# A four-block model step on eight cores: mask read-back in two transfers, and three small pieces of work placed elsewhere

## What was changed

It does four things. The masks are read back in two transfers of half the size: the first where the one transfer was, the second once VectorE has made both blocks of `zF` (signal `ffn`); the masked products 0 and 1 wait for the first, 2 and 3 for the second. The turn of the second block of maxima is issued inside the first column scores, ahead of their last four matmuls, and no longer behind them. The second block of `zT` is copied out of PSUM by VectorE, between the quotients and the backward scans, and no longer by ScalarE. The centring of the value weights goes from behind the output projection to the place of two `keep_warm` matmuls, in front of the matmuls that wait for z2, and ScalarE's copy of its result goes behind the conversion of the last weights.

```diff
--- before.py
+++ after.py
@@ -304,8 +304,13 @@
             sp.dma_start(rows[:, P:2 * P], pairs[:]).then_inc(s["rows_out"], 16)
             sp.wait_ge(s["rows_out"], 32)
             sp.wait_ge(s["av_full"], len(GROUPS))
-            sp.dma_start(wmask[:].rearrange("p g t e -> p g (t e)"),
-                         bass.AP(rows.tensor, 0, [[2, P], [4 * P, H1 // 2], [1, 2 * P]])).then_inc(s["wmask"], 16)
+            half = H1 // 4
+            sp.dma_start(wmask[:, 0:half].rearrange("p g t e -> p g (t e)"),
+                         bass.AP(rows.tensor, 0, [[2, P], [4 * P, half], [1, 2 * P]])).then_inc(s["wmask"], 16)
+            sp.wait_ge(s["ffn"], NB)
+            sp.dma_start(wmask[:, half:2 * half].rearrange("p g t e -> p g (t e)"),
+                         bass.AP(rows.tensor, half * 4 * P,
+                                 [[2, P], [4 * P, half], [1, 2 * P]])).then_inc(s["wmask_odd"], 16)
 
             sp.wait_ge(s["out_ready"], 1)
             sp.dma_start(d["out"][:, 0], out[:, 0]).then_inc(s["out_left"], 16)
@@ -498,9 +503,8 @@
                 A.activation(zaug[:, n], bk(n)[:, 0:T], ACT.Copy).then_inc(s["zaug"], 1)
             act.wait_ge(s["den_max2"], 1)
             reciprocal(rec[:, 2], fwds[0][:, 1])
-            for kb in range(NB):
-                act.wait_ge(s["zT_full"], kb + 1)
-                A.activation(zT[:, kb], bk(kb)[:, 0:T], ACT.Copy).then_inc(s["zT"], 1)
+            act.wait_ge(s["zT_full"], 1)
+            A.activation(zT[:, 0], bk(0)[:, 0:T], ACT.Copy).then_inc(s["zT"], 1)
             load(SIGMOID_SET)
             for k in range(NB):
                 act.wait_ge(s["o_full"], k + 1)
@@ -515,8 +519,6 @@
                 link(A.activation(wr_back[:, k], mat("r1")[:, k], ACT.Identity, scale=col(MAA_COL["r"] + k), bias=0.0))
                 A.activation(mat("r1")[:, k], mat("r1")[:, k], ACT.Identity, scale=keep_r[:, k:k + 1],
                              bias=0.0).then_inc(s["wr"], 1)
-            act.wait_ge(s["wv_full"], 1)
-            A.activation(flat(wvc[:]), bk(4), ACT.Copy).then_inc(s["wvc"], 1)
             act.wait_ge(s["below"], 1)
             A.activation(sgp[:], below[:], ACT.Sigmoid)
             A.activation(sgn[:], below[:], ACT.Sigmoid, scale=-1.0).then_inc(s["router_sig"], 1)
@@ -537,6 +539,8 @@
             act.wait_ge(s["w_bits"], 1)
             A.activation(wbf[:].rearrange("p k o -> p (k o)"), w16[:].bitcast(F16), ACT.Copy,
                          scale=256.0).then_inc(s["wbf"], 1)
+            act.wait_ge(s["wv_full"], 1)
+            A.activation(flat(wvc[:]), bk(4), ACT.Copy).then_inc(s["wvc"], 1)
             act.wait_ge(s["r1_full"], 1)
             for e in range(GH):
                 last = A.activation(rm[:, 1, e], bk(1)[:, 0:OWN], ACT.Identity, scale=col(QUAD_COL + e), bias=0.0)
@@ -580,7 +584,7 @@
         def _(pe):
             mm = nc.tensor.matmul
 
-            def scores(dst, kind, kb, base, left, right, masked_at, order, ready):
+            def scores(dst, kind, kb, base, left, right, masked_at, order, ready, amid=lambda: None):
 
                 n = 2 * P if kind == "wide" else P
                 for g in order:
@@ -592,6 +596,8 @@
                 for b, (c, e) in enumerate(blocks):
                     for part in range(n // P):
                         at = slice(part * P, part * P + P)
+                        if b == len(blocks) - 1 and part == n // P - 1:
+                            amid()
                         for g in range(RG):
                             rows = slice(32 * g, 32 * g + 32)
                             last = mm(four(base + g, n)[:, b, at], left(rows, e, c), right(rows, e, c)[:, at],
@@ -649,13 +655,14 @@
                     last = nc.tensor.transpose(bk(TURN_BANK[kb])[:, t * P:(t + 1) * P], mx[:, t, kb], ident)
                 last.then_inc(s["mt_full"], 1)
 
-            def column_scores(u, order, ready):
+            def column_scores(u, order, ready, amid=lambda: None):
                 kind, kb, base = ST_UNITS[u]
                 keys = slice(0, P) if kind == "wide" else slice(P, T)
                 tokens = slice(0, T) if kind == "wide" else slice(P, T)
 
                 scores("st_full", kind, kb, base, lambda rows, e, c: ke[rows, e, c, keys],
-                       lambda rows, e, c: qe[rows, e, c, tokens], LATER_TURNED, order, ready)
+                       lambda rows, e, c: qe[rows, e, c, tokens], LATER_TURNED, order, ready,
+                       amid)
 
             def weighted_wide(n):
                 kb, rp = GROUPS[n]
@@ -733,8 +740,7 @@
                 if g == 0:
                     pe.wait_ge(s["max_in"], NB)
 
-            column_scores(0, (3, 1, 0, 2), turned_in)
-            turned_max(1)
+            column_scores(0, (3, 1, 0, 2), turned_in, lambda: turned_max(1))
             column_scores(1, (3, 2, 1, 0), turned_in_odd)
             column_scores(2, range(RG), lambda g: pe.wait_ge(s["probs"], g // 2 + 1))
 
@@ -763,20 +769,13 @@
 
             pe.wait_ge(s["in_o0"], 16)
             for k in range(NB):
-                pe.wait_ge(s["zT"], k + 1)
+                pe.wait_ge(s[("zT", "zT_odd")[k]], 1)
                 for o in range(NB):
                     last = mm(bk(SUM_BANK[o])[:, 0:T], mat("o0")[:, k, o * P:(o + 1) * P], zT[:, k],
                               start=False, stop=(k == NB - 1))
                     if k == NB - 1:
                         last.then_inc(s["o_full"], 1)
 
-            pe.wait_ge(s["in_rwkv"], 16)
-            pe.wait_ge(s["in_consts"], 16)
-            for k in range(NB):
-                for o in range(NB):
-                    last = mm(bk(4)[:, k * C + o * P:k * C + (o + 1) * P], mat("v1")[:, o, k * P:(k + 1) * P],
-                              const("centre"), start=True, stop=True)
-            last.then_inc(s["wv_full"], 1)
             pe.wait_ge(s["in_switch"], 16)
             for k in range(NB):
                 pe.wait_ge(s["z1"], k + 1)
@@ -815,7 +814,6 @@
                 n = (i + kb) % RG
                 return slice(32 * i, 32 * i + 32), slice(32 * n, 32 * n + 32)
 
-            pe.wait_ge(s["wvc"], 1)
             pe.wait_ge(s["bd1"], 1)
             for k in range(TOPK):
                 if k == 1:
@@ -864,7 +862,12 @@
 
             pe.wait_ge(s["in_offset"], 16)
             own = pe.value_load(offset[0:1, 0:1], min_val=0, max_val=OWN)
-            keep_warm(2, 4)
+            pe.wait_ge(s["in_consts"], 16)
+            for k in range(NB):
+                for o in range(NB):
+                    last = mm(bk(4)[:, k * C + o * P:k * C + (o + 1) * P], mat("v1")[:, o, k * P:(k + 1) * P],
+                              const("centre"), start=True, stop=True)
+            last.then_inc(s["wv_full"], 1)
             for k in range(NB):
                 pe.wait_ge(s["wr"], k + 1)
                 pe.wait_ge(s["z2"], k + 1)
@@ -1152,6 +1155,8 @@
 
             for k in range(NB):
                 quotient(1, k)
+            dve.wait_ge(s["zT_full"], NB)
+            V.tensor_copy(zT[:, 1], bk(1)[:, 0:T]).then_inc(s["zT_odd"], 1)
             scans(2, 0, True).then_inc(s["num_scans2"], 1)
             dve.wait_ge(s["ratio"], NB)
             for k in range(NB):
@@ -1257,7 +1262,7 @@
 
             def decay_scores(n):
                 dve.wait_ge(s["score_full"], n + 1)
-                dve.wait_ge(s["wmask"], 16)
+                dve.wait_ge(s[("wmask", "wmask_odd")[n // 2]], 16)
                 kb, rp = divmod(n, 2)
                 h = 16 * kb + 8 * rp
                 if n == 0:
```

## The computation

```
def _bi_wkv(r, k, v, w, u, time_emb):          # forward and backward scans over T
    ...
    num = nf + nb - ekv + euk * vf
    den = df + db - ek + euk
    base = sigmoid(r) * (num / maximum(den, 1e-08))
    return base * (0.8 + 0.2 * tf)

x = x + attn(cond(x, fside, fside, w, u, cond_512), Wq, Wk, Wv, Wo)      # 16 heads, causal softmax
x = x + ffn(cond2(x, fside, fside, ...), switch_w, ..., w1, w2, w3, b3)  # top 2 of 8 experts, then w3
x = x + decay_attn(cond(x, fside, fside, ...), time_decay, Wr, Wk, Wv, Wg, Wo, gamma, beta)
x = x + fp8_matmul(cond2(x, fside, fside, ...), weight, ...)
    # in decay_attn: att = rc @ kc * w_mat; y = att @ vc + rc @ state * wb; per head: (y - mean(y)) / sqrt(var + EPS)
```

## Where the time went without the edit

| what | value |
|---|---|
| time, median of 3 runs | 80.31 us (80.2 to 81.47) |
| time of the profiled execution, and its span on the slowest core (6) | 79.55 us, 76.9 us |
| span of cores 0 to 7 | 75.1, 74.8, 75.8, 74.8, 76.3, 75.3, 76.9, 76.4 us |
| mean granted TensorE clock of the cores | 0.983 to 0.996 |
| busy: PE, DVE, ACT, POOL | 63.8, 62.8, 48.0, 21.8 us |
| transfer of `wmask`, 2048 KB, issued at 35.38 us | lands after 16.4 us |
| idle time inside L837 on cores 4, 6, 7 that the chain names "issue" | 0.90, 1.45, 1.18 us; no such piece on the other five cores |
| next fetches of TensorE's instructions seen in the DMA view (one packet of queue 8 each) | about 55.3 and 63.4 us |
| first matmul of L873 starts (the one that needs z2) | 54.76 us |

### Profiler output for the unedited kernel

One profiled execution on the slowest core, in us unless ns is written; L12 is line 12 of the kernel. 1 busy time (PEld: TensorE's weight loads), 2 busy tenths in 40 slices (PEclk: granted clock), 3 DMA queues, 4 the chain that ended last, 5 costly groups with the idle time before them and its releaser, 6 DMA issues.

```text
span 76.9 us, 1858 instructions; the slowest of 8 cores (74.8 to 76.9 us)
## 1 busy us (share of the span) xinstructions
PE 63.8 (83%) x713; PEld 45.0 (58%) x713; DVE 62.8 (82%) x156; ACT 48.0 (62%) x103; POOL 21.8 (28%) x35
## 2 busy tenths in 40 slices
PE   4987877998899878999999899389699999878120
PEld 1326534886478456667796575057597897767010
DVE  0089999899999989997959978547899898966790
ACT  3276288059999855998599876702845069569300
POOL 7030000600799920009200003700000770491000
PEclk9999999999999999999999999999999999999996
DMA  0928999999997100000477967840000000000002
GB/s 5 192 81 187 239 288 292 343 335 333 309 310 272 61 13 0 0 0 0 80 73 136 173 111 173 199 155 0 9 0 0 0 0 9 0 0 0 4 0 68
DMA packets 4586, 8.55 MB, mean 111 GB/s; under 512 B 834, under 2 KB 3682, under 8 KB 4322
## 3 DMA queue, kind: packets, MB, share of 16 engines
q1 hardware_dynamic: 4000, 8.23, 40.3%
q10 hardware_dynamic: 578, 0.21, 1.8%
HBM read 8.29 MB, written 0.16 MB: 110 GB/s over the span
## 4 chain that ended last, share of the span: by engine, by line
PE 42%; DVE 36%; ACT 9%; issue 5%; DMA 4%; DVEq 1%
DVE fwd_odd L998 5%; DVE row_max L1079 5%; PE bank L597 4%; DMA lead<-in_lead 4%; PE bank L862 4%; ACT L400 3%; PE bank L762 3%; DVE fwd_even L998 3%; DVE row_max L1087 3%; DVE bwd_odd L996 3%; PE bank L891 3%; PE bank L873 3%; PE bank L664 2%; PE bank L856 2%; DVE bwd_even L996 2%
## 5 line engine op out<-in xcount | busy, mean ns | idle before, releaser
L400 ACT ACT_TABLE_LOAD x6 | 7.7, 1283 | 1.2 <-PEq L1402 1.2
L588 PE MATMUL bank<-consts_bf 128*128 128x256 bf16 (+1 forms) x24 | 5.0, 311 | 1.5 <-DVE q_heads L1095 1.0
L605 PE MATMUL bank<-still 128*128 128x512 bf16 x15 | 5.0, 492 | 1.1 <-POOL still L325 1.1
L996 DVE TENSOR_TENSOR_SCAN bwd_odd<-seq,numbers 128x255 f32<-128x255 f32 (+1 forms) x8 | 5.6, 719 | 0.0
L998 DVE TENSOR_TENSOR_SCAN fwd_even<-numbers,seq 128x256 f32<-128x256 f32 x8 | 5.3, 680 | 0.0
L1265 DVE TENSOR_TENSOR probs<-bank,wmask 128x1024 f32<-128x1024 f32 x4 | 4.8, 1218 | 0.6 <-PE bank L891 0.6
L996 DVE TENSOR_TENSOR_SCAN bwd_even<-seq,numbers 128x255 f32<-128x255 f32 x8 | 5.2, 670 | 0.0
L998 DVE TENSOR_TENSOR_SCAN fwd_odd<-numbers,seq 128x256 f32<-128x256 f32 (+1 forms) x8 | 5.1, 675 | 0.0
L456 ACT ACTIVATE probs<-bank 128x1024 f32<-128x1024 f32 x4 | 3.9, 1020 | 1.9 <-PE bank L597 1.9
L1079 DVE TENSOR_REDUCE row_max<-bank 128x4 f32<-128x1024 f32 x4 | 4.8, 1220 | 0.0
L635 PE MATMUL bank<-z,weights 128*128 128x256 f32 x16 | 3.9, 388 | 0.4 <-DVE z L1054 0.4
(11 more groups left out here) (251 smaller groups left out, 182.9 us busy)
## 6 DMA issues: line engine op xcount, KB each, us to landing
switch<-in_switch SPq DMA_DIRECT2D x1, 2048.0 KB, 15.2
wmask<-decay_rows SPq DMA_DIRECT2D x1, 2048.0 KB, 16.4
weights<-in_weights SPq DMA_DIRECT2D x1, 1280.0 KB, 18.0
weights<-in_weights SPq DMA_DIRECT2D x1, 768.0 KB, 7.0
weights<-in_weights SPq DMA_DIRECT2D x1, 512.0 KB, 10.0
consts<-in_consts SPq DMA_DIRECT2D x1, 470.5 KB, 8.4
fk<-in_fside SPq DMA_DIRECT2D x1, 256.0 KB, 3.0
x<-in_x SPq DMA_DIRECT2D x1, 256.0 KB, 3.9
```

What stands on the lines that cost most here:

```text
L400: A.add_instruction(mybir.InstLoadActFuncSet(name=nc.get_next_instruction_name(), act_func_set_id=which))
L588: mm(four(base + g, n)[:, :, masked_at[kind]], identb, (later if masked_at is LATER else later_turned).unsqueeze(1).to_broadcast([P, 512 / ...
L605: mm(bk(at), still[:, 0:P], still[:], start=True, stop=True)
L996: return V.tensor_tensor_scan(b, seq[:, m, k, 1:T][:, ::-1], decay.to_broadcast([P, T - 1]), 0.0, ALU.add, ALU.mult)
```

## Expected

The prediction took one chain of waits through TensorE, ScalarE and VectorE to bound the kernel. Its terms summed to 1.5 us less than 80.31, or 78.8 us; allowing for a slowest core without the stall, it took 78.9 us, range 78.3 to 80.0.

## Timing with the edit

Run time went down by 4.3%.

The kernel after takes 76.84 us (median of 76.63, 76.84 and 76.88), where the kernel before took 80.2 and 80.31 us: a ratio of 0.957, 95% interval 0.953 to 0.961, so 3.4 us less. Two further executions of each kernel (79.24 and 79.82 us after, 81.47 and 81.49 us before) belong to a slower state with a lower granted TensorE clock on some cores, and the ratios here are formed without such executions.

The account below looks back on a forecast made before the run.

Parts of the forecast that it names:

- the idle piece: Expert matmuls, cores 4, 6 and 7: 0.90 to 1.45 us read as TensorE out of instructions, its fetch behind mask packets.
- the first half of the masks: Mask read-back before the expert matmuls' stall: half the masks should land by about 45 us, leaving the fetch a free queue.
- The end of the stall: Expert matmuls: the slowest core loses its stall, then core 2, 1.1 us shorter than core 6, sets the end; worth 1.1 us.
- The second half of the masks: Moves from about 50 to 59 us, over the next fetch; no new stall expected, as TensorE has scores and two waits ahead.
- zT on VectorE: ScalarE drops a 0.38 us copy before the sigmoid's table load; VectorE's 0.42 us copy falls in waiting time; worth 0.3 us.
- The turn inside the column scores: The turn comes earlier, but VectorE is busy until about 28.0 us and shifted queries started at 28.12 us; worth 0.1 us.
- The centring before z2: Takes 1.05 us where two warming matmuls took 0.59 us, ending near 54.4 us, before the z2 matmuls; worth 0.

## Looking back

### Why the prediction was too small

**What made the kernel faster.** TensorE no longer runs out of instructions. In the kernel before, the fetch of its next 16,384 bytes was asked for just as a 2 MB transfer of masks began; on some cores the packet started only at 47.4 to 48.0 us in place of 35.6 to 36.2 us, and TensorE stood still in the middle of the expert matmuls for 0.90 to 1.45 us, and for up to 2.41 us in kernels with the same unbroken traffic. With the masks in two transfers and a pause between them, and nothing else changed, the kernel took 77.36 us in place of 79.71 us (ratio 0.970). With the masks in one transfer, but the same fetch asked for 78 instructions earlier, it took 77.38 us (0.969). With the two transfers issued back to back it took 80.11 us (1.005). The stall began behind the 9th of the 32 passes on each stalled core, and behind the 12th when three matmuls and their weight loads were left out ahead of it: a fixed place in the list of instructions. The full change took 76.84 us (0.957, interval 0.953 to 0.961), from 80.2 and 80.31 us; the forecast was 78.9 us, with a range of 78.3 to 80.0 us.

**The cause was right.** The forecast read the idle piece, which waited for no semaphore, as a fetch held up behind the masks' packets, and these kernels show it. It expected the first half of the masks to land by about 45 us and the fetch to be free by then: the half landed at 40.5 to 45.0 us, and the fetch started at 44.20 us at the latest. The page "Runtime: NRT & Kernel Launch" of the Trainium skill, section "Instruction fetch mechanics", has each engine fetch 256 instructions at a time over a DMA queue of its own; the packets of 16,384 bytes agree.

**The size of that term was wrong, and this is the step that failed.** The end of the stall was put at 1.1 us, the distance from the slowest core to the longest core without a stall, in one execution. With the two transfers alone it was worth 2.4 us (79.71 to 77.36 us); by the spans it is 1.8 us inside the span and 0.8 us outside it. Three things were missing.

- *The yardstick was a core delayed by something else.* Core 2 was at 75.8 us because its x landed late: its first shifted queries start at 26.05 us, beside 24.99 to 25.50 us on the others. The five cores that did not stall include four at 74.8 to 75.3 us. On core 6 the stall made the stage from gelu to zF 4.16 us in place of 2.46 us, and the two stages behind it 0.06 and 0.08 us longer: 1.84 us. Over the executions from which the ratio was formed the longest span is 77.3 us before (median) and 75.5 us with the two transfers alone: 1.8 us.
- *The late fetch had a price outside the span.* The time exceeded the longest span by 2.35 to 2.97 us in every execution of the kernel before whose spans are known, and by 1.74 to 1.98 us in every other kernel here. Most cores of the kernel before whose third fetch came late fetched one more block at 76.9 to 78.7 us, behind their last instruction. With six instructions of TensorE fewer the stalls were there and the excess was 1.8 us; with the two transfers alone, and no instruction fewer, it was 1.8 us too. That is 0.8 us. In the full change either the split or the shorter list of TensorE could have removed it: with one transfer again and the other three parts kept the excess was 1.75 to 1.87 us. The excess of 2.65 us was to be seen in the profiled execution, but there was then nothing to compare it with.
- *One execution is one draw.* The 1.1 us came from an execution of 79.55 us with a longest span of 76.9 us, but was taken off 80.31 us, the time of others. The longest span of the kernel before ran from 76.4 to 77.6 us in its executions of up to 80.20 us. Behind a stall the clock can fall as well: in one execution with the masks in one transfer again and the other three parts kept, seven cores idled for 0.77 to 2.11 us, and behind idles of 1.31 to 1.86 us four of them fell to half the granted clock. Two cores that had both idled for 1.31 us differ by it: with the clock at 0.50 the w3 matmuls took 3.40 us and the span was 77.8 us, with it at full 1.99 us and 76.8 us. Executions above 81 us, in most of which a core of the kernel before shows a lowered clock, are left out of the 3.4 us. A time that is set by the slowest of eight cores follows the tail of such draws, not their middle.

Together: 1.8 us in the span, 0.8 us outside it, and 0.5 us from the parts below are 3.1 of the 3.4 us. The rest lies within the spread of the kernel before: its executions below 81 us ran from 79.03 to 80.31 us, and the two that stand against the 76.84 us, 80.2 and 80.31 us, are at the top of it.

**The second half of the masks.** The forecast had it over the next fetch without a new stall. No stall came, but not because TensorE had other waits ahead of it: on all eight cores that fetch had started 1.35 to 1.49 us before the half was issued (48.19 and 49.63 us on core 2), so the two hardly met.

**zT on VectorE:** forecast 0.3 us, measured 0.26 us (stage from the reciprocal to z1: 4.19 us before, 3.93 us after). The table load starts right behind the first copy, and VectorE's copy of 0.41 us falls in time in which it waited for the sigmoid.

**The turn inside the column scores:** forecast 0.1 us, measured 0.22 us (8.60 us before, 8.38 us after, in a stage that holds nothing else of the change). VectorE was taken as busy until the end of its last small instruction in the records, about 28.0 us, which left 0.1 us. But from the start of the copy of `iscale` to the start of the shifted queries it is 0.85 us before (core 1) and 0.63 us after (core 2): the queries now start 0.08 us before the recorded end of that small instruction, where they started 0.13 us behind it. They take 0.88 and 0.87 us.

**The centring before z2:** forecast 0, measured 0. It ends at 52.15 us on core 2, just in time, and the matmuls that need z2 start at 52.21 us; the stages from zF to z2 and on to the masked product are as long as before (2.76 and 5.85 us).

### What to carry to other kernels

An idle piece of an engine that waits for no semaphore, in the middle of a run of like instructions and only on some cores, is to be laid beside the instruction fetches in the DMA records: if a fetch ends shortly before the engine goes on, the cure is a pause in the bulk traffic or a fetch that is asked for at another time, and both are cheap. Cutting a transfer into pieces without a pause did nothing (ratio 1.005 to the kernel before, with all other parts of the change in it). A stall that begins three matmuls later when three matmuls are left out ahead of it points to the list of instructions. When a random stall on some cores is priced, compare like stages of stalled and unstalled cores, look at the time outside the span as well, take the time from the same execution as the spans, and expect the slowest of eight to show the worst draw.

### What the runs showed of the hardware that was not expected

A fetch of 16,384 bytes on its own queue lay behind the masks' packets until 47 to 49 us, some 12 us after the transfer was issued, while 1.37 MB went by. The page "DMA: Bandwidth & Descriptors" of the Trainium skill, section "Queues, rings and completion order", lets each DMA engine take turns between queues packet by packet; a turn for the fetch after each packet would have brought it far sooner, if it was asked for at 35.6 to 36.2 us as on the cores where it went ahead, and the records here do not show one. They do not hold the time at which a fetch is asked for.

TensorE goes on 1.30 to 1.55 us after the end of the packet in two executions of the kernel before, and 1.3 to 1.6 us after it with one transfer in the kernel after; with six instructions fewer one core went on after 0.92 us.

An idle time of TensorE does not lower its clock each time: after 1.31 us it fell to 0.50 on two cores and stayed at 1.00 on a third, and after 2.11 and 2.41 us it stayed. All falls in mid-kernel in these traces followed an idle TensorE; the one in the profiled execution of the kernel after followed a wait of TensorE until 30.87 us, with `iscale` landed at 29.3 us.

The length of an engine's instruction list can cost time at the end: with six instructions fewer the part outside the span was 1.8 us in place of 2.5 to 3.0 us.
